# Expert rows kept in lists by plain stores and fetched back at the end, in place of indirect additions to the output

**Trace summary.** The page is one execution under the profiler, slowest core; times in us unless marked ns, Lnnn a source line. Parts: engine busy times, 40 slices in busy tenths (PEclk is TensorE's granted clock), DMA queues, the critical chain, the costliest instruction groups (busy, mean ns, idle before and its releaser), DMA issues. The chain is left out here.

```text
span 3196.3 us, 69265 instructions
## 1 busy us (share of the span) xinstructions
PE 1940.5 (61%) x12257; PEld 1224.2 (38%) x12258; DVE 1393.3 (44%) x4107; ACT 957.4 (30%) x2393; POOL 2186.3 (68%) x2013
## 2 busy tenths in 40 slices
PE   0055577777778766676676666565656445556727
PEld 0023255554545444454444344332323213234525
DVE  6755555555555554554444343333334213122231
ACT  4512144434333333333233232121212102123314
POOL 2475556777777777777777777777777777777612
PEclk9976699999898888898888787776777667678969
DMA  7554434444444444444444444444444433444422
GB/s 235 184 146 123 122 94 110 117 115 116 118 118 112 111 116 116 112 115 122 114 117 111 116 114 112 113 115 110 115 110 114 106 108 112 122 110 112 83 55 38
DMA packets 275750, 368.59 MB, mean 115 GB/s; under 512 B 99226, under 2 KB 215834, under 8 KB 275102
## 3 DMA queue, kind: packets, MB, share of 16 engines
q0 software_dynamic: 115824, 261.68, 32.6%
q10 hardware_dynamic: 71134, 66.90, 7.3%
q1 hardware_dynamic: 88144, 33.36, 4.0%
HBM read 273.96 MB, written 87.82 MB: 113 GB/s over the span
## 5 line engine op out<-in xcount | busy, mean ns | idle before, releaser
L627 POOL DMA_INDIRECT ring<-normed_rows,idx_now x1568 | 1566.7, 999 | 527.8 <-issue 432.5
L794 PE MATMUL psum<-ring,onehot 128*128 x1968 | 630.5, 459 | 697.9 <-PEq L790 685.1
L794 PEld LDWEIGHTS psum<-ring,onehot 128*128 x1968 | 211.3, 108 | 1039.1 <-issue 941.5
L643 POOL DMA_INDIRECT out<-ys,node x215 | 357.6, 1663 | 210.0 <-POOLq L642 118.2
L921 PE MATMUL psum<-xhi,w1hi 128*128 128x128 f16 x1720 | 388.0, 235 | 56.8 <-PEq L915 47.2
L1369 DVE TENSOR_TENSOR onehot<-iota_k,dst_f 128x512 f32 x492 | 340.8, 694 | 147.3 <-DVEq L1366 141.4
L921 PE MATMUL psum<-xhi,w1lo 128*128 128x128 f16 x1720 | 373.6, 227 | 0.6
L921 PE MATMUL psum<-xlo,w1hi 128*128 128x128 f16 x1720 | 373.6, 227 | 0.0
L938 PE MATMUL psum<-w2hi,hid_hi 128*128 x860 | 271.8, 316 | 113.3 <-PEq L934 111.5
L633 POOL DMA_INDIRECT routed_rows<-rows,pos x200 | 208.6, 1043 | 180.1 <-POOLq L649 118.5
L1151 ACT ACTIVATE g<-psum,fb1s 128x128 f32<-128x128 f32 x860 | 245.8, 368 | 278.1 <-ACTq L1149 276.3
(11 more groups left out here) (202 smaller groups left out, 2530.3 us busy)
## 6 DMA issues: line engine op xcount, KB each, us to landing
tile_in<-routed_rows ACTq DMA_DIRECT2D x215, 136.0 KB, 2.3
ring<-normed_rows,idx_now POOLq DMA_INDIRECT x1568
xin<-in_x SPq DMA_DIRECT2D x10, 1280.0 KB, 8.6
normed_rows<-pair SPq DMA_DIRECT2D x10, 1280.0 KB
xw<-in_x ACTq DMA_DIRECT2D x25, 512.0 KB
out<-y ACTq DMA_DIRECT2D x25, 512.0 KB
ys<-in_ffn_W ACTq DMA_DIRECT2D x16, 512.0 KB, 4.1
idx_now<-in_src_cols SPq DMA_DIRECT2D x398, 2.0 KB
```

The costliest lines, as they stand in the source:

```text
L627: pool.indirect_dma_start(ring[:, (g * U + j) * 2 * D:(g * U + j + 1) * 2 * D], None, table, bass.IndirectOffsetOnAxis(ap=idx_now[:, g, j: ...
L643: pool.indirect_dma_start(out, bass.IndirectOffsetOnAxis(ap=node[:, q:q + 1], axis=0), ys[:, q, :], None, compute_op=ALU.add).then_inc(add ...
L794: ins = pe.matmul(agg(bank), onehot[:, bass.ds(at + j * P, P)], ring[:, bass.ds(row + j * 2 * D, 2 * D)], start=start and j == 0, stop=False)
```

**Timings so far.**

- time, median of 3 runs (lowest to highest): 3190.59 us (3190.12 to 3196.59)
- the profiled execution: its time, its span: 3198.09 us, 3196.3 us
- GpSimd busy: 2186.3 us, 68%
- TensorE busy (matmul): 1940.5 us, 61%
- VectorE busy: 1393.3 us, 44%
- ScalarE busy: 957.4 us, 30%
- mean granted clock of TensorE: 0.819 of full speed
- moved by transfers: 368.59 MB, 115 GB/s

**Task.**

```python
x = x + gnn(layernorm(x))        # agg = segment_sum(h[src], dst); two matmuls; norm; relu
xn = layernorm(x) * gamma + beta
top_vals, top_idx = top_k(xn @ Wr + br, 2); w = softmax(top_vals)
for e in range(8):
    y_e = gelu(xn @ W1[e] + b1[e]) @ W2[e] + b2[e]
    y = y + y_e * w_full[..., e, None]
x = x + y
```

**Patch.** The expert's output tile is stored by a plain transfer of ScalarE to the tile's own place in a second list in DRAM (`ysd`), four tiles in flight, instead of being added to the output by GpSimd. The list is cleared ahead, eight clearings of 512 KB a step. The places of every step's rows are kept (`pos_of`). Once the tiles before the last step's routing are out, GpSimd fetches each node's two expert rows back, 256 nodes (half a step) at a time; SyncE loads the output rows of that half, VectorE adds the two fetched blocks, SyncE stores the sum. Eight halves are summed before the last step's second norm, fifteen beside the last 15 tiles, the other 27 after them. GpSimd's loop now serves all steps at two points of four sendings each. The rows sent are 264 values wide instead of 272. The core of the diff:

```diff
-RW = 272
-AT_GATE, AT_ID = D, D + E
+RW = D + E
+AT_GATE = D
+NY = 4
+AHEAD = 8
+HALVES = 2 * (STEPS - 1)
-SERVES = 4
+SERVES = 2
+    ysd = nc.dram_tensor("expert_rows", (XS_ROWS, D), F32, kind="Internal").ap()
...
             def serve(i):
-                if i > 0:
-                    tile_added()
-                add_tile(2 * i)
                 if i == 0:
                     wait_places()
-                send(2 * i)
-                send(2 * i + 1)
-                tile_added()
-                add_tile(2 * i + 1)
+                for n in range(2 * WPS // SERVES):
+                    send(2 * WPS // SERVES * i + n)
+
+            def fetch_back(n):
+                pool.wait_ge(back_free, 1)
+                pool.sem_inc(back_free, -1)
+                for i in range(2):
+                    for j in range(2):
+                        at = j * WPS + 2 * (n % 2) + i
+                        pool.indirect_dma_start(
+                            back[:, n % 2, j, i, :], None, ysd,
+                            bass.IndirectOffsetOnAxis(ap=pos_of[:, n // 2, at:at + 1], axis=0)).then_inc(back_in[n % 2], 16)
...
-            for b in range(1, FFN_FROM + 1):
-                pool.reg_load(n_before, rounds[0:1, b:b + 1])
...
-                        for g in range(G):
-                            gather_batch(g)
-                wait_places()
-                for n in range(2 * WPS):
-                    send(n)
...
+            pool.wait_ge(tiles_out, 1)
+            for n in range(AHEAD):
+                fetch_back(n)
             wait_places()
             for n in range(2 * WPS):
                 send(n)
-            for m in range(TAIL):
-                add_tile(m % NT)
-                tile_added()
+            for n in range(AHEAD, HALVES):
+                fetch_back(n)
+            pool.wait_ge(last_tiles_out, 1)
+            for n in range(HALVES, HALVES + 2):
+                fetch_back(n)
...
+            sp.wait_ge(y_kept, 16 * STEPS)
+            for n in range(2):
+                load_y(n)
+            for n in range(HALVES + 2):
+                sp.wait_ge(y_sum, 1)
+                sp.sem_inc(y_sum, -1)
+                done = y_back[n % 2] if n < HALVES else y[:, 2 * (n % 2):2 * (n % 2) + 2, :]
+                sp.dma_start(out_half[half_of(n)], done).then_inc(sum_out, 16)
+                if n + 2 < HALVES:
+                    sp.wait_ge(sum_out, 16 * (n + 1))
+                    load_y(n + 2)
...
             def scale_out(m, s):
...
-                act.activation(node[:, m % NT:m % NT + 1], tile_in.bitcast(I32)[:, m % NT, AT_ID:AT_ID + 1],
-                               ACT.Copy).then_inc(act_chain, 1)
...
-                act.sem_inc(ys_ready, 1)
+                act.dma_start(ysd[bass.ds(at, P), :], ys[:, m % NY, :]).then_inc(y_out[m % NY], 16)
+
+            def clear(e, k):
+                act.dma_start(ys_part[k][e], pad_row[:, 0:D].unsqueeze(1).broadcast_to([P, WPS, D])).then_inc(cleared, 16)
...
                 if tiles:
                     gelu(0, s)
+                    clear(0, b + 1)
                     load_tile(2, s)
...
+            def sum_back(steps_of):
+                for n in steps_of:
+                    s = n % 2
+                    own = y_back[s] if n < HALVES else y[:, 2 * s:2 * s + 2, :]
+                    dve.wait_ge(back_in[s], 16 * 4 * (n // 2 + 1))
+                    if n < HALVES:
+                        dve.wait_ge(y_in[s], 16)
+                        dve.sem_inc(y_in[s], -16)
+                    dve.tensor_tensor(own, own, back[:, s, 0], ALU.add).then_inc(chain, 1)
+                    settle()
+                    dve.tensor_tensor(own, own, back[:, s, 1], ALU.add).then_inc(chain, 1)
+                    settle()
+                    dve.sem_inc(back_free, 1)
+                    dve.sem_inc(y_sum, 1)
...
                 add_x(0)
+                sum_back(range(AHEAD))
                 moments(y)
...
-                more_tiles(TAIL, lambda: None)
+                more_tiles(TAIL, lambda m: sum_back(range(AHEAD + m, AHEAD + m + 1)))
+                sum_back(range(AHEAD + TAIL, HALVES + 2))
```

More of the change, by code:

```diff
@@ L102, in gnn_moe_kernel @@
         held_row = sb("held_row", [1, 128], I32)
-        rounds = sb("rounds", [1, 8], I32)
+        rounds = sb("rounds", [1, 4], I32)
         serve_row = sb("serve_row", [1, SERVES, 32], I32)
@@ L156, in gnn_moe_kernel @@
             sums = fsb("sums", [1, 2, 64 + WINDOWS])
-            cut_f = fsb("cut_f", [1, 3, 32])
             at_f = fsb("at_f", [1, SERVES + 1, 32])
-            cut_i = fsb("cut_i", [1, 2, 32], I32)
+            cut_i = fsb("cut_i", [1, 1, 4], I32)
             prime0 = fsb("prime0", [1, 2, 16])
@@ L222, in _ @@
                 pool.memset(serve_row[:], 1 << 20)
[L223 to L227, removed]
+                pool.memset(new_row[:], 1 << 20).then_inc(pool_const, 1)
                 def rests(c0, u):
@@ L412, in _ @@
                 upto = sums[:, 1, 64:64 + WINDOWS].rearrange("o (b i) -> o b i", i=WPS)
-                dve.tensor_scalar(cut_i[:, 0, 0:STEPS], upto[:, :, 2], float(2 * G - 1), None, ALU.add)
-                dve.tensor_scalar(cut_i[:, 1, 0:STEPS], upto[:, :, 3], float(G - 1), None, ALU.add).then_inc(chain, 1)
+                dve.tensor_scalar(cut_i[:, 0, 0:1], upto[:, STEPS - 1, 3:4], float(G - 1), None,
+                                  ALU.add).then_inc(chain, 1)
                 settle()
-                dve.tensor_scalar(cut_i[:, :, 0:STEPS], cut_i[:, :, 0:STEPS], GB, None,
-                                  ALU.logical_shift_right).then_inc(chain, 1)
+                dve.tensor_scalar(rounds[:, 0:1], cut_i[:, 0, 0:1], GB, None, ALU.logical_shift_right).then_inc(chain, 1)
                 settle()
[L419 to L432, removed]
                 cap = at_f[:, SERVES, :]
@@ L444, in _ @@
                 dve.tensor_tensor(at_f[:, 0:SERVES, 0:STEPS], at_f[:, 0:SERVES, 0:STEPS],
-                                  cap[:, 0:STEPS].unsqueeze(1).broadcast_to([1, SERVES, STEPS]), ALU.min)
-                dve.tensor_scalar(cut_f[:, 0, 0:1], cut_f[:, 2, FFN_FROM:FFN_FROM + 1], float(G), None,
-                                  ALU.mult).then_inc(chain, 1)
+                                  cap[:, 0:STEPS].unsqueeze(1).broadcast_to([1, SERVES, STEPS]),
+                                  ALU.min).then_inc(chain, 1)
                 settle()
-                dve.tensor_copy(at_f[:, 0:SERVES, FFN_FROM:FFN_FROM + 1],
-                                cut_f[:, 0, 0:1].unsqueeze(1).broadcast_to([1, SERVES, 1])).then_inc(chain, 1)
+                dve.memset(at_f[:, 0:SERVES, 0:1], 0.0).then_inc(chain, 1)
                 settle()
-                dve.tensor_tensor(serve_row[:, :, FFN_FROM + 1:STEPS], at_f[:, 0:SERVES, FFN_FROM + 1:STEPS],
-                                  at_f[:, 0:SERVES, FFN_FROM:STEPS - 1], ALU.subtract).then_inc(chain, 1)
+                dve.tensor_tensor(serve_row[:, :, 1:STEPS], at_f[:, 0:SERVES, 1:STEPS],
+                                  at_f[:, 0:SERVES, 0:STEPS - 1], ALU.subtract).then_inc(chain, 1)
                 settle()
@@ L503, in gnn_moe_kernel @@
         pos = sb("pos", [P, 2, WPS], I32)
+        pos_of = sb("pos_of", [P, STEPS, 2 * WPS], I32)
         tab = sb("tab", [1, 2, 2, 32], I32)
@@ L510, in gnn_moe_kernel @@
         tile_in = sb("tile_in", [P, NT, RW])
-        node = sb("node", [P, NT], I32)
-        ys = sb("ys", [P, NT, D])
+        ys = sb("ys", [P, NY, D])
+        back = sb("back", [P, 2, 2, 2, D])
         xhi = [sb(f"xhi{n}", [P, KD * P], F16) for n in range(2)]
@@ L569, in gnn_moe_kernel @@
         f2_free = sem("f2_free")
-        ys_ready = sem("ys_ready")
-        ys_free = sem("ys_free")
-        added = sem("added")
+        y_out = [sem(f"y_out{q}") for q in range(NY)]
+        tiles_out, last_tiles_out = sem("tiles_out"), sem("last_tiles_out")
+        back_in = [sem(f"back_in{s}") for s in range(2)]
+        y_in = [sem(f"y_in{s}") for s in range(2)]
+        back_free, y_sum, sum_out = sem("back_free"), sem("y_sum"), sem("sum_out")
         y_free = sem("y_free")
@@ L587, in gnn_moe_kernel @@
         out_dma = sem("out_dma")
+        y_kept = sem("y_kept")
+        cleared, rest_cleared = sem("cleared"), sem("rest_cleared")
         w_dma = [sem(f"w_dma{s}") for s in range(2)]
@@ L593, in gnn_moe_kernel @@
         shift_step = shift0[:].rearrange("p (a i) -> p i a", i=WPS)
-        stage = [ys[:, 4 * n:4 * n + 4, :].rearrange("p a n -> p (a n)") for n in range(2)]
+        ys_list = ysd[0:E * CAP, :].rearrange("(e c) d -> e c d", e=E)
+        ys_part = ys_list[:, 0:ROWS, :].rearrange("e (k p n) d -> k e p n d", p=P, n=WPS)
+        ys_more = ys_list[:, ROWS:CAP, :].rearrange("e p d -> p e d")
+        ys_spare = ysd[E * CAP:XS_ROWS, :].rearrange("(n p) d -> p n d", p=P)
+        out_half = out.rearrange("(h i p) d -> h p i d", i=2, p=P)
+        tile_flat = tile_in[:].rearrange("p q d -> p (q d)")
```

(178 more changed lines are left out.)

5 lines of the change are left out of this document (removed).

**After the run.** Run time went up by 1.8%.

The changed kernel takes 3247.67 us (median of 4 runs, 3243.94 to 3249.89) against 3190.53 us for the kernel before, measured beside it: a ratio of 1.0183, 95% interval 1.0169 to 1.0197. It is 57 us slower; 110 us faster was forecast. The profiled execution took 3249.89 us, its span is 3248.2 us.

The account below looks back on a forecast made before the run. The prediction took GpSimd, issuing every indirect transfer in order, to bound the kernel from about 1000 us. Its sum was 3190 - 315 (additions) + 186 (closing stretch) + 20 (clearings), about 3080 us, between 2970 and 3200.

Parts of the forecast that it names:

- GpSimd bounds the kernel from about 1000 us: From about 1000 us on, GpSimd issues every indirect transfer in order; gathers, sendings and additions together take 397 of 400 us.
- 315 us come off the path: Additions off GpSimd: about 5 us a step for seven early steps, 12 for five, 17 for ten later, last window 50.
- the last window: The stretch of the last 32 tiles: 50 us come back there once the additions are off GpSimd.
- 20 us for the clearings: Eight 512 KB clearings a step on the tile loads' queue lengthen a load from 2.3 towards 4.1 us: 20 us charged.
- 186 us for the closing stretch: Fetches and sums, 5.3 us a half step: about 30 us exposed before the last norm, 146 at the end, 10 draining.
- The strongest way to the other side: Clearings and stores delay tile loads, only some 150 us return, closing halves take 6.5 us: near 3260 us; slower given 0.18.

**Why the prediction was wrong.**

The main cause of the measured outcome: taking the additions off GpSimd gives back 232 to 244 us and not 315, and this is outweighed by the 195 us of the closing stretch together with the 111 us of stores and clearings. Step by step, each alone: without any of the new work and without additions the kernel takes 2942 us (one run) instead of 3186; the stores bring it to 3018, the clearings to 3053, the closing stretch to 3248 us.

- **GpSimd bounds the kernel from about 1000 us: right in when it begins, but by little at first.** The forecast read it from a stretch in which gathers, sendings and additions filled 397 of 400 us. With the additions left out of the kernel before, nothing was won by step 9 (1 us, at 975 us), 45 us over steps 10 to 14 (9 a step), and 144 us over steps 15 to 23 (16 a step).
- **315 us come off the path: too much, 232 to 244 were measured** (one run with the additions alone taken out, and one with the new order of GpSimd's program as well). For late steps the size was about right, 16 us a step for the 17 forecast. In the early and middle steps, where 35 us for seven and 60 us for five were counted, 46 came: the additions were mostly hidden there. With them gone GpSimd waits for the step's places instead, 359.0 us over the kernel before without additions and 388.7 over the changed kernel, where it was 118.5 us. TensorE's busy 277 of 400 us (1100 to 1500 us) looked like room. In the changed kernel, 1000 to 1400 us, SyncE waits 279.5 us for TensorE to use a batch and only 32.0 us for gathers to land (before: 112.7 and 199.1), so TensorE's program is the limit there, at some 73% busy. That the rest of its time goes into short hand-overs with ScalarE and VectorE is read from its waits, of which the longest listed there is 3.8 us; no run took one of them out. For the last window 50 us were forecast. With the additions alone left out it took 226 instead of 263 us, 37 less.
- **20 us for the clearings, nothing for the stores: this is the step that failed most.** It measured 111 us, 35 for the clearings and 76 for the stores (some 70 by the traces, since the one run without stores is 6 us ahead before any tile is stored). The forecast priced only tile loads that land later. They did, 3.4 instead of 2.3 us, but with the clearings left out and the stores kept they land in 2.3 us again (medians), so the stores cost what they cost without that. They had no term in the sum, and no reason was given. ScalarE is on the tiles' chain: it issues the store between scaling one tile and preparing the next, which then starts 0.53 us later. In the last window, where tile follows tile through this chain, a tile took 9.0 us in place of 7.3 without stores, and TensorE's mean granted clock was 0.80 instead of 0.90. So the 50 us forecast for that window became 4 in the changed kernel: 263 us before, 259 after. The same 215 stores put behind the next tile's gelu gave 28 us back, 2990 us instead of 3018. What the stores cost before the last window, some 30 us, stays unexplained.
- **186 us for the closing stretch: right, in its parts too.** It measured 195 us by leaving it out, at 5.4 us a half step set by GpSimd's issuing (5.3 forecast). By the traces with and without it, 40 us stand before the last step's routing (30 forecast) and 152 behind it (156 forecast).
- **The strongest way to the other side,** that stores and clearings delay TensorE's chain, that only some 150 us come back and that the time ends near 3260 us, is about what happened: 133 us came back before the closing stretch (3186 to 3053), and the time was 3248 us. Its means were later tile loads and a closing stretch at 6.5 us a half. Later tile loads can at most account for the clearings' 35 us, and the half steps took 5.4 us. Its time was near the truth in part by offsetting errors, and the slower outcome had been given a chance of 0.18.

The sum: 315 - 244 = 71 us too much gain, 111 - 20 = 91 us too little for transfers, 195 - 186 = 9 us for the closing, 171 us together, against 168 us between forecast and time (the kernel before was 4 us faster beside these runs than beside the changed kernel).

The Trainium skill says in "Trainium Kernel Development and Optimization", section Key Constraints, that transfers issued from SyncE's, ScalarE's and GpSimd's queues run on the same 16 engines, and that issuing from several saves only the sequencer's issue time. No run here shows the shared engines by themselves. The traces agree in so far as the bytes stay: the additions wrote 28.2 MB (87.82 MB with them, 59.64 without) and the stores in their place wrote 28.2 MB (86.84 against 58.65), while GpSimd is rid of 2.45 us an addition and 0.53 us a store come into ScalarE's chain.

**What to carry to other kernels.**

An engine that fills a stretch without a gap is the limit only down to the next chain below it, and an engine with a busy share of 70 to 75% can be that chain; take the work out once, without its replacement, and see where the freed engine waits. Work moved to an idle engine is not free if that engine's instructions are in a dependent chain: price the issue at its place in the order, and try it behind the instruction that the next stage waits for (here 28 of the stores' 76 us came back). Work gathered into a stretch at the end has little left to hide behind: the 200 fetches, at the pace of the gathers, and the sums after them added 195 us there, four fifths of what all the additions had cost on the path.

**What the runs showed of the hardware.**

Half a microsecond on the tiles' chain cost 1.5 us a tile over sixteen tiles of the last window (9.0 us with the store right after the tile's scaling, 7.5 with the store one place later), and 28 us of the window. With the store in its first place TensorE's mean granted clock over the last window was 0.80 of full speed, with stores later 0.89 and without them 0.90, means that lie between its two levels of 1.2 and 2.4 GHz. The work was the same in all three. Of the 28 us, TensorE's busy time makes 12.6 (170.93 against 158.36 us for the same matmuls) and its idle time 15.4. The 27 tiles in the window times 0.53 us are 14 us, so an estimate from these rows is that about half of the loss is the wait itself and the other half the lower clock that came with it. Which brought on the other was not separated. The matmuls of the second expert layer show the clock in their mean time. From 2590 to 2840 us (busy, mean ns, idle before) with the stores in their first place:

```profile
L876 PE MATMUL psum<-w2hi,hid_hi 128*128 x105 | 37.1, 353 | 0.1
```

and, from 2550 to 2770 us, without stores:

```profile
L876 PE MATMUL psum<-w2hi,hid_hi 128*128 x108 | 31.8, 295 | 0.1
```

The window of the kernel before, with additions and without stores, also stood at 0.80, and took 263 us; with the additions alone left out it took 226 us at 0.89:

```profile
2750.00:3013.00 263.00, 168.70 (x1243) 113.09 (x1244) 55.98 (x106) 77.98 (x229) 198.94 (x182) 0.80 0.47 111
```
